# The first two steps of a two-layer transformer kernel written out, and the second layer's conditioning made in six pieces

**Profiler page.** The page is one execution under the profiler, slowest core; times in us unless marked ns, Lnnn a source line. Parts: engine busy times, 40 slices in busy tenths (PEclk is TensorE's granted clock), DMA queues, the critical chain, the costliest instruction groups (busy, mean ns, idle before and its releaser), DMA issues.

```text
span 851.5 us, 14915 instructions
## 1 busy us (share of the span) xinstructions
PE 715.9 (84%) x5592; PEld 592.5 (70%) x5592; DVE 442.5 (52%) x950; ACT 414.8 (49%) x799; POOL 286.5 (34%) x299
## 2 busy tenths in 40 slices
PE   3769687999999999789886878698989899898977
PEld 3638375988788888677764756566767676766767
DVE  4242354474756464566644657356565755645240
ACT  2212335565555555555453563565636465554622
POOL 4112005152332324433332451733415161322343
PEclk9956555799998989799997989899999999999989
DMA  6348533343444434303132351220403221130100
GB/s 183 91 95 229 117 83 79 79 88 86 98 102 102 93 87 95 103 19 108 22 92 67 106 146 37 59 83 12 116 16 83 58 78 50 38 89 2 43 20 15
DMA packets 110250, 67.46 MB, mean 79 GB/s; under 512 B 41242, under 2 KB 108042, under 8 KB 110180
## 3 DMA queue, kind: packets, MB, share of 16 engines
q1 hardware_dynamic: 109764, 66.27, 31.2%
q10 hardware_dynamic: 416, 0.26, 0.1%
HBM read 30.27 MB, written 7.11 MB: 44 GB/s over the span
## 4 chain that ended last, share of the span: by engine, by line
PE 44%; DVE 21%; ACT 11%; POOL 10%; issue 8%; SPq 4%; DMA 1%; ACTq 1%; POOLq 0%; DVEq 0%
DVE mx L919 9%; PE ps L1164 7%; PE ps L1359 6%; PE ps L1190 5%; PE ps L1341 4%; POOL g_lo L474 4%; PE ps L1254 3%; PE ps L1323 3%; PE ps L1106 3%; ACT prob L630 3%; PE ps L1246 3%; PE ps L1293 2%; POOL qk_row L482 2%; DVE ss L881 2%; SPq L345 2%
## 5 line engine op out<-in xcount | busy, mean ns | idle before, releaser
L474 POOL TENSOR_TENSOR g_lo<-g_y,g_hi 128x768 fp32r<-128x768 f32 x48 | 87.8, 1842 | 258.3 <-ACT g_hi L654 258.3
L1341 PE MATMUL ps<-hs,w 128*128 128x256 f32 (+1 forms) x1008 | 143.1, 295 | 7.5 <-ACT g_y L649 4.7
L1341 PEld LDWEIGHTS ps<-hs,w 128*128 128x128 f32 (+1 forms) x1008 | 128.6, 194 | 18.5 <-ACT g_y L649 8.1
L630 ACT ACTIVATE prob<-ps 128x512 f32<-128x512 f32 x192 | 104.3, 598 | 67.7 <-PE ps L1285 36.0
L1359 PE MATMUL ps<-w,g_hi 128*128 128x288 f32 x576 | 126.8, 305 | 0.1
L919 DVE TENSOR_REDUCE mx<-ps 128x2 f32<-128x512 f32 x128 | 82.4, 687 | 40.1 <-PE ps L1254 40.1
L1359 PEld LDWEIGHTS ps<-w,g_hi 128*128 128x128 f32 x576 | 95.3, 192 | 4.7 <-POOL g_lo L474 0.3
L649 ACT ACTIVATE g_y<-ps 128x256 f32<-128x256 f32 x144 | 54.9, 382 | 88.4 <-PE ps L1341 71.6
L1359 PE MATMUL ps<-w,g_lo 128*128 128x288 f32 x288 | 89.0, 309 | 0.0
L1164 PE MATMUL ps<-wqkv,hs 128*128 128x288 f32 (+1 forms) x448 | 83.6, 337 | 5.5 <-DVE wqkv L793 5.5
L1164 PEld LDWEIGHTS ps<-wqkv,hs 128*128 128x128 f32 (+1 forms) x448 | 71.2, 216 | 14.3 <-issue 9.4
(11 more groups left out here) (132 smaller groups left out, 1172.0 us busy)
## 6 DMA issues: line engine op xcount, KB each, us to landing
stack<-qk_h SPq DMA_DIRECT2D x128, 126.0 KB
stack<-qk_l SPq DMA_DIRECT2D x64, 126.0 KB
w_raw<-in_w SPq DMA_DIRECT2D x6, 576.0 KB, 6.1
w_raw<-in_w SPq DMA_DIRECT2D x6, 432.0 KB, 5.7
xp<-in_x SPq DMA_DIRECT2D x16, 144.0 KB, 3.2
ada_w<-in_ada_w SPq DMA_DIRECT2D x8, 288.0 KB
stack<-qk_h SPq DMA_DIRECT2D x128, 18.0 KB
v_scratch<-qk_row SPq DMA_DIRECT2D x16, 144.0 KB, 2.7
```

The lines of the kernel that those rows point to most:

```text
L474: pool.tensor_tensor(g_lo[:, 3 * j:3 * j + 3, :], g_y[:, (u + j) % 2, :, :], g_hi[:, 3 * j:3 * j + 3, :].bitcast(F32), ALU.subtract).then_ ...
L630: act.activation(prob[:, i % RING, :], ps[:, (S0, S1)[e % 2], :], ACT.Exp).then_inc(exp_done, 1)
L1341: ins = pe.matmul(ps[:, (W0, W1)[m % 2], 0:TOK], w1[0:rows, b, m * P:(m + 1) * P], hs[0:rows, 1, a, :], start=(n == 0), stop=(n == len(PAS ...
```

**Starting point.**

| what | before |
|---|---|
| time, median of 3 runs | 855.81 us (852.96 to 860.45) |
| the profiled execution: time, span | 853.71 us, 851.5 us |
| TensorE busy | 715.9 us (84%) in 5592 matrix instructions |
| VectorE, ScalarE, GpSimd busy | 442.5, 414.8, 286.5 us (52%, 49%, 34%) |
| chain that ended last, by engine | PE 44%, DVE 21%, ACT 11%, POOL 10%, issue 8% |
| the window from 90 to 100 us | TensorE busy 2.88 us, VectorE 6.72, ScalarE 3.62, GpSimd 0.88 |

**Task.**

```python
def L0(x, c):                                    # (8, 256, 288), (8, 288)
    ada = silu(c) @ ada_w + ada_b                # (8, 6 * 288)
    shift_msa, scale_msa, gate_msa, shift_mlp, scale_mlp, gate_mlp = jnp.split(ada, 6, axis=1)
    x = x + gate_msa[:, None, :] * _attention(_modulate(_layernorm(x), shift_msa, scale_msa), qkv_w, qkv_b, proj_w, proj_b)
    x = x + gate_mlp[:, None, :] * _mlp(_modulate(_layernorm(x), shift_mlp, scale_mlp), fc1_w, fc1_b, fc2_w, fc2_b)
    return x                                     # 16 heads of 18, hidden width 1152

def L1(x, c):
    mod = silu(c) @ ada_w.T + ada_b              # made from c alone: it does not need L0
    shift_msa, scale_msa, gate_msa, shift_mlp, scale_mlp, gate_mlp = jnp.split(mod, 6, axis=-1)
    gate_msa, gate_mlp = jnp.tanh(gate_msa), jnp.tanh(gate_mlp)
    h = modulate(rmsnorm(x, g1, D), scale_msa, shift_msa)
    ...                                          # q and k are normalised by head; softmax attention
    x = x + gate_msa[:, None, :] * o
    m = gelu(modulate(rmsnorm(x, g2, D), scale_mlp, shift_mlp) @ fc1_w.T + fc1_b) @ fc2_w.T + fc2_b
    return x + gate_mlp[:, None, :] * m

def reference(x, c, ...):
    return L1(L0(x, c), c)
```

**Change tried.** Steps -2 and -1 are no longer calls of `step`; on every engine their work for units 0 and 1 is written out ahead of step 0. The loads and the normalisation of unit 0 stand ahead of the conditioning, those of unit 1 ahead of the conditioning's second part, and this part (`condition(1)`) stands between the two units' projections. The splits of `wproj` move into step 0, those of `w1` into step 1 (on ScalarE behind the last exponentials but two, ahead of `modulate(O, 1)`), and those of `w2` to the end of step 1. The second layer's conditioning is made one row at a time: in each of steps 0 to 5 SP loads 288 columns into `ada_piece`, TensorE multiplies at the end of the step into the bank `M1`, and VectorE copies it out; `tanh` runs in step 5.

```diff
+        ada_piece = sb("ada_piece", [P, 3, D])
...
-            ada_w1 = sw("ada_w1", [P, 3, COND])
...
+            def load_piece(k):
+
+                wait(sp, ada_ps, 3 + k)
+                at = k * ADA_KIND if k < 4 else 4 * ADA_KIND + (k - 4) * D
+                sp.dma_start(ada_piece[:, 0:2, :], A["ada_w1"][:, 0:2, at:at + D]).then_inc(piece_in, 16)
+                sp.dma_start(ada_piece[0:REM, 2, :], A["ada_w1"][0:REM, 2, at:at + D]).then_inc(piece_in, 16)
+                sp.dma_start(ada_piece[REM:REM + 1, 2, :], A["ada_b1"][0:1, at:at + D]).then_inc(piece_in, 16)
...
+                if n == 0:
+                    load_w2(0)
+                if 0 <= n < 6:
+                    load_piece(n)
+                if n == 6:
+                    store_gates(1)
...
         @block.gpsimd
...
+                if n == 1:
+                    blocks_low(w1_raw, w1, 0, w1_hi, w1_lo)
...
-                if n == -2:
+                if n == 0:
                     blocks_low(wproj_raw, wproj, 0, wp_hi, wp_lo)
-                if n == -1:
-                    blocks_low(w1_raw, w1, 0, w1_hi, w1_lo)
-                if n == 0:
+                if n == 1:
                     for c in range(3):
                         w2_low(0, c)
...
         @block.scalar
...
                 chunk(6)
+                if n == 1:
+                    blocks_high(w1_raw, w1, 0, w1_in, W_DMAS, w1_hi, 3, F)
                 if is_unit(O):
                     modulate(O, 1)
...
+                    if n == 0 and i == turn:
+                        act.wait_ge(b2_chain, 2)
+                        blocks_high(wproj_raw, wproj, 0, wp_in, WP_DMAS, wp_hi, 2, D)
                     if i == turn:
                         negate_max(X)
                         max_rows(X)
...
+                if n == 1:
+                    w2_high(0)
+                if n == 5:
                     act.wait_ge(rows_set, 4)
                     act.activation(ada_rows[1], ada_rows[1], ACT.Tanh).then_inc(tanh_done, 1)
-                if n == 0:
-                    w2_high(0)
...
         @block.vector
...
+            def piece_out(k):
+
+                dve.wait_ge(ada_ps, 4 + k)
+                src = ps[:, M1, 0:3 * NB].rearrange("p (c b) -> p c b", c=3)
+                if k >= 4:
+                    dve.tensor_copy(ada_rows[1][:, k - 4, :], ps[0:NB, M1, 0:D]).then_inc(rows_set, 1)
+                elif k % 2 == 0:
+                    shift_of(src, 1, k // 2).then_inc(mod_set, 1)
+                else:
+                    scale_of(src, 1, k // 2).then_inc(mod_set, 1)
...
+                if n == 1:
+                    blocks_rest(w1_raw, w1, 3, F)
...
-                if n == -2:
+                if n == 0:
                     blocks_rest(wproj_raw, wproj, 2, D)
-                    conditions(0, 1)
-                    gate_rows(0)
-                if n == -1:
-                    conditions(1, 0)
-                    gate_rows(1)
-                    blocks_rest(w1_raw, w1, 3, F)
+                if 0 <= n < 6:
+                    piece_out(n)
...
         @block.tensor
...
+            def condition_piece(k, u):
+
+                pe.wait_ge(piece_in, 48 * (k + 1))
+                pe.wait_ge(mx_done, n_half(u + 1))
+                if k < 4:
+                    ins = kind_product(lambda m, blk: ps[0:m, M1, blk * NB:(blk + 1) * NB], ada_piece, 0)
+                else:
+                    ins = gate_product(ps[0:NB, M1, 0:D], ada_piece, 0)
+                ins.then_inc(ada_ps, 1)
...
                 pe.wait_ge(wide_done, u + 1)
+                if u < 4:
+                    pe.wait_ge(mod_set, u + 3)
+                elif u < 6:
+                    pe.wait_ge(rows_set, u - 1)
...
-                if n == -2:
-                    condition(0, 1)
-                if n == -1:
-                    condition(1, 0)
-                    condition(1, 1)
+                if 0 <= n < 6:
+                    condition_piece(n, X)
 
             pe.wait_ge(const_in, 16 * 4)
-            pe.wait_ge(gain_chain, 7)
-            condition(0, 0)
-            for n in range(-2, NU + 2):
+            condition(0)
+            transpose_z(0, 0)
+            pe.wait_ge(hi_done, 1)
+            pe.wait_ge(wq_lo, 2)
+            pe.wait_ge(wr_done, 1)
+            for i in range(5):
+                qk_block(0, i)
+            transpose_z(1, 0)
+            pe.wait_ge(wr_done, 2)
+            for t in range(NT):
+                values(0, t)
+            condition(1)
+            pe.wait_ge(hi_done, 2)
+            pe.wait_ge(qkl_done, 3)
+            for i in range(4):
+                qk_block(1, i)
+            for k in range(4):
+                max_scores(0, k)
+            transpose_max(0)
+            qk_block(1, 4)
+            for t in range(NT):
+                values(1, t)
+            for n in range(0, NU + 2):
                 step(n)
```

More of the change, by code:

```diff
@@ L189, in build @@
         set_up, b2_chain, fill_in, zero_in = sem("set_up"), sem("b2_chain"), sem("fill_in"), [sem("zero_in0"), sem("zero_in1")]
-        ada_in = [[sem(f"ada_in{l}{p}") for p in range(2)] for l in range(2)]
+        ada_in, piece_in = [sem("ada_in0"), sem("ada_in1")], sem("piece_in")
         ada_ps, mod_set, rows_set, tanh_done, gates_out = (
@@ L229, in _, with load_ada @@
         def _(sp):
-            def load_ada(layer, part):
-                to, w, b, done = ada_w[layer], A[f"ada_w{layer}"], A[f"ada_b{layer}"], ada_in[layer][part]
+            def load_ada(part):
+                to, w, b, done = ada_w0, A["ada_w0"], A["ada_b0"], ada_in[part]
                 kinds = slice(2 * part, 2 * part + 2)
@@ L305, in store_gates @@
                 wait(sp, tanh_done, layer)
-                sp.dma_start(gates_dram[layer].rearrange("b g d -> b (g d)"), ada_rows[layer]).then_inc(gates_out, 16)
+                sp.dma_start(gates_dram[layer], ada_rows[layer]).then_inc(gates_out, 16)
             def stack_rows(u, side):
@@ L366, in v_to_groups @@
                              v_dram[par].rearrange("(j g) (h d) -> h j g d", j=8, h=H)).then_inc(v_in[par], 16)
[L368 to L383, removed]
             def step(n):
@@ L422, in step @@
                     load_w1(1)
-                if n == -2:
[L424 to L427, removed]
-                if n == -1:
[L429 to L432, removed]
-            for n in range(-2, NU + 2):
+            for half in range(NT):
+                sp.dma_start(xp[:, half, :], A["x"][0, P * half:P * half + P, :].rearrange("(j r) d -> r j d", r=H)).then_inc(xp_in, 16)
+            sp.dma_start(c_t[:, :, :], A["c_t"]).then_inc(c_in, 16)
+            for tile, name in ((ident, "ident"), (mask_w, "mask_w"), (gains, "gains"), (apart, "apart")):
+                sp.dma_start(tile[...], A[name]).then_inc(const_in, 16)
+            load_ada(0)
+            load_wqkv(0)
+            load_ada(1)
+            load_xp(1)
+            for layer in range(2):
+                sp.dma_start(b2_raw[:, layer * D:(layer + 1) * D], A[f"b2{layer}"][0:2, :]).then_inc(bias_in, 16)
+            sp.wait_ge(set_up, 3)
+            for half in range(2):
+                for side in range(2):
+                    sp.dma_start(stack[64 * half + KDATA:64 * half + KMAX, 0, side, :].rearrange("p (h t) -> p h t", t=P).bitcast(F32),
+                                 apart_r[:, side, :].unsqueeze(1).to_broadcast([8, H, P]).bitcast(F32)).then_inc(fill_in, 16)
+                sp.dma_start(stack[64 * half + KMAX:64 * half + KSUM, 0, 1, :].rearrange("p (h t) -> p h t", t=P).bitcast(F32),
+                             ones_r[0:1, :].unsqueeze(1).to_broadcast([1, H, P]).bitcast(F32)).then_inc(fill_in, 16)
+            stack_rows(0, 0)
+            stack_rows(0, 1)
+            stack_tail(0)
+            load_xp(2)
+            v_to_groups(0)
+            load_wproj(0)
+            load_w1(0)
+            stack_rows(1, 0)
+            stack_rows(1, 1)
+            stack_tail(1)
+            v_to_groups(1)
+            store_gates(0)
+            sp.wait_ge(gates_out, 16)
+            for n in range(0, NU + 2):
                 step(n)
@@ L545, in _ @@
             pool.memset(v_sb[:, :, :, DH:DH + 1].rearrange("p a t e -> p (a t) e"), 1.0).then_inc(set_up, 1)
+            norm_scale(0, 0)
             blocks_low(wqkv_raw, wqkv, 0, wq_hi, wq_lo)
-            for n in range(-2, NU + 2):
+            h_lo(0, 0)
+            norm_scale(1, 0)
+            h_lo(1, 0)
+            for n in range(0, NU + 2):
                 step(n)
@@ L551, in _, with rest_high @@
         def _(act):
+            def rest_high(raw, c, end, tmp):
+                wait(act, wr_done, tmp)
+                act.activation(sq[0:KREM, 0:end - c].bitcast(F32R), raw[0:KREM, 2, c:end], ACT.Copy).then_inc(wt_done, 1)
             def blocks_high(raw, w, layer, w_in, dmas, hi, tmp, width):
@@ L556, in blocks_high @@
                 for c in range(0, width, QKW):
-                    end = min(c + QKW, width)
```

(196 more changed lines are left out.)

15 lines of the change are left out of this document (8 added, 7 removed).

**After the run.** The kernel now needs 1.0% more time.

| | before | after |
|---|---|---|
| time, median of 20 runs | 855.04 us | 862.28 us |
| ratio after to before, 95% interval | | 1.0105 (1.0082 to 1.0127) |
| the profiled execution's span | 851.5 us | 857.8 us |
| TensorE busy | 715.9 us | 708.6 us |
| first product with V, of unit 0 | 100.44 us | 66.08 us |

The change makes the kernel slower by 1.05%, about 9 us. The ratio is of the means of fast runs, without the seven runs of the kernel before that took over 1.5% longer than its fastest; by the medians of all 20 it is 1.0085, 7 us. The lower rows, starts on TensorE's timeline, say where. The first product with V comes 34.4 us earlier, close to the 37 us that the prediction took off. The lead is 27.8 us at the maxima of unit 1 and 20.7 us at the end of step 0.

The account below looks back on a forecast made before the run. Until about 100 us a chain of waits through the conditioning was taken to bound the kernel, afterwards TensorE; 37 us gained less 21 us given back, net 16 to 17, gave 838 us, between 825 and 848.

Parts of the forecast that it names:

- The step on the splits: Steps 1 and 2: w1's split holds the maxima, 4 us; fc2 waits for w2's split, 6.5 us.
- the gains, 37 us: Until about 100 us, three gaps of TensorE shrink by 6.5, 8.5 and 22 us, 37 us in all.
- three gaps of TensorE: Before unit 0's projection, before unit 1's projection, and from 71.82 us to the exponentials: 6.5, 8.5 and 22 us off.
- 22 us for the second layer's conditioning: From 71.82 us its products, copies and tanh hold the exponentials until 99.39; unit 1's remaining projection fills the wait instead.
- The step on the pieces: Six conditioning pieces, the same products: one falls partly into a wait, the others add to a busy TensorE; 9 us lost.
- the split of wproj: Moved into step 0, it costs 1.5 us.
- The strongest way to a slower kernel: Each piece stalls TensorE some 4 us more, both splits cost twice their figures: about 866 us; chance of slower 0.04.

**Why the prediction was wrong.**

The prediction was 838 us, and the kernel went from 855.04 to 862.28 us: 1.0085 by these medians, 1.0105 by the ratio that all differences below use.

**The main cause of the slowdown** is that the splits of fc1's and fc2's weights moved from steps -1 and 0, where the engines waited, into steps 1 and 2. With both at the end of step 0 and all else as changed, the kernel took 0.9886 of the time before instead of 1.0105, 18.7 us less (10 to 27); with only that of fc1's weights there 10.4 us less, with only that of fc2's 10.9. The loss is larger than the whole slowdown of 9 us.

**The step on the splits: right in mechanism, too small.** The prediction charged 4 us for w1 (fc1's weights) ahead of the reordering of rows that the next maxima wait for, without a row for it, and 6.5 us for w2 (fc2's) ahead of fc2, 10.5 us in all; they measured 10.4 and 10.9, together 18.7. The waits came where it put them, 5.16 and 4.73 us. What it left out is the lower clock of the work behind them: from the start of fc2 in step 2 TensorE's granted clock was 0.83 over 18 us and later 0.58 over 12 us, against 1.00 and 0.79 with both splits in step 0, where the same two stretches of work took 16.8 and 7.4 us instead of 18.9 and 9.9. Step 2 grew by 9.7 us, twice its wait. How much of this the wait itself causes stays open: with the split of w1 alone moved back, a wait of 4.34 us at the same place made step 2 only 5.0 us longer.

**The step that failed by most: the gains, 37 us.** The prediction took 6.5, 8.5 and 22 us off three gaps of TensorE, and all three closed nearly as forecast: unit 0's projection came 7.7 us earlier, unit 1's followed the conditioning without the 8.8 us pause, from unit 0's transposed maxima to the first product with V 8.9 us passed instead of 28.8, and that product came 34.4 us earlier. But the prediction took the last and largest, 22 us for the second layer's conditioning, from the chain of waits, and that chain names only the path that ended last. Beside it, SyncE's queue was issuing the 24 copies of unit 1's q and k, about 0.8 us each, from 69.06 to 91.67 us, and then waited for the gates until 103.6. With nearly all of the second layer's products left out of the kernel before, it gained 9.1 us (ratio 0.9894; 3 to 15), unit 2's copies started only 7.8 us earlier, and the chain up to 130 us turned from TensorE's conditioning (29%) to the issuing of such copies (46%). In the changed kernel the same queue is on the chain from 25 to 118 us: TensorE waits 9.0 us for unit 1's rows, and 7.2 us for a normalisation whose input, the residual xr, is loaded behind unit 2's copies. With the 15 loads of the output projection's weights (wproj) issued from ScalarE instead, xr's load came 4.3 us earlier and the kernel took 4.5 us less (0 to 9).

The Trainium skill says of this, in "Trainium Kernel Development and Optimization", section "Key Constraints", that all issuing queues share the same 16 DMA engines and that issuing from several engines saves only the sequencer's issue time. The trace agrees in part: with wproj's loads on ScalarE 9.4 us of issue left SyncE's queue and 4.3 us of them were still won at xr, while wqkv's first copies, which wait for loads, started 3.0 us later. The Trainium skill's page "DMA: Bandwidth & Descriptors", section "Issuing engines are not separate DMA queues", adds that this time "is usually small relative to the DMA itself". The trace has no time to landing for these copies to compare a single one with; added up, 24 issues of 0.8 us are about 19 us for each unit, on the queue that the chain of the first steps runs through.

**The step on the pieces: right, as far as the noise shows.** 9 us were forecast, for one piece partly in a wait and the others added to a busy TensorE; without the six pieces the kernel took 9.1 us less (0.9999 against 1.0105; 3 to 15). Piece 0, with 7.0 us of wait and product the dearest on TensorE, seems free, since step 1 waits for xr either way (its transposes start at 126.15 us with it and at 125.88 without). Those in steps 1 to 3 take 2.06 us each on a busy TensorE. Put beside the 9.1 us (3 to 15) that the conditioning had cost in one block, making it in pieces moved the cost, and no lowering of it is shown.

**The sum.** Without the two splits the change is worth 9.7 us, without the pieces too about 19 (9.7 and 9.1, added and not run together), against some 36 forecast (37 less 1.5 for the split of wproj, which no run measured by itself), and the splits cost 18.7 against 10.5. The strongest way to a slower kernel that the prediction named, stalls of 4 us at each piece and splits of twice the figures, was nearly right in its second half. Its 866 us does not come out of these terms: 838 with 24 us for six pieces and 10.5 for the splits is 872.5, and that the measured 862.28 lies near 866 bears out the splits alone.

**What to carry to other kernels.**

A chain of waits shows the path that ended last, and not how far behind the next one is; before a long stretch on it is priced at its full length, look at what the queues issued beside it, because leaving that stretch out of the old kernel is a cheap test of its worth. Work that prepares weights belongs where the engines already wait for something else: the same splits cost 18.7 us more in steps 1 and 2 than at the end of step 0, where the 2.9 us by which they delayed TensorE ran into a wait for a load that was there anyway. Where many small copies go through one queue, their issue time is a resource like an engine's, and a load that the next step needs should not stand behind all of them.

**What the runs showed of the hardware that was not expected.**

The work behind a wait can run at a lower clock for longer than the wait itself: behind the 4.73 us wait of step 2 TensorE was granted 0.83 over 18 us, where the kernel without that wait was granted 1.00. Later in the step it was granted 0.58 over 12 us, against 0.79 without the wait. But the loss is not a fixed multiple of the wait: a wait of 4.73 us came with a step 9.7 us longer, and a wait of 4.34 us at the same place, with the split of fc1's weights moved back to step 0, with one 5.0 us longer, because the later stretch was then granted 1.00. What decided between 0.58 and 1.00 there no run here shows.

Copies on one queue have a price by their number: each took about 0.8 us of SyncE's queue to issue (0.77 to 0.82 us for most), about 19 us for the 24 of a unit, and this queue, busy beside TensorE in the kernel before, was the next path when the second layer's products were taken out (46% of the chain up to 130 us).
